# Second channel half of keys, queries and relative terms copied from tile to slot, channels in dimension-major order

### What is the reference?

```python
def _L1_conv_ref(x, w_qkv, b_qkv, w_proj, b_proj, rel_pos_h, rel_pos_w):
    B, H, W, C = x.shape                       # 8, 16, 16, 192
    nH, D = (NUM_HEADS, HEAD_DIM)              # 12, 16
    scale = D ** (-0.5)
    S = H * W
    qkv = x.reshape(B, S, C) @ w_qkv + b_qkv
    qkv = qkv.reshape(B, S, 3, nH, D).transpose(2, 0, 3, 1, 4)
    q, k, v = (qkv[0], qkv[1], qkv[2])
    attn = jnp.einsum('bnsd,bntd->bnst', q * scale, k)
    Rh = _gather_rel_pos(H, rel_pos_h)         # rel_pos[i - j + size - 1]
    Rw = _gather_rel_pos(W, rel_pos_w)
    r_q = q.reshape(B, nH, H, W, D)
    rel_h = jnp.einsum('bnhwc,hkc->bnhwk', r_q, Rh)
    rel_w = jnp.einsum('bnhwc,wkc->bnhwk', r_q, Rw)
    attn = (attn.reshape(B, nH, H, W, H, W) + rel_h[..., :, None] + rel_w[..., None, :]).reshape(B, nH, S, S)
    attn = jax.nn.softmax(attn, axis=-1)
    out = jnp.einsum('bnst,bntd->bnsd', attn, v)
    out = out.transpose(0, 2, 1, 3).reshape(B, H, W, C)
    return out @ w_proj + b_proj
...
    x = x + _L0_conv_ref(_gn(x), ...)
    x = x + _L1_conv_ref(_gn(x), ...)
    t = _to_tokens(x)
    t = t + _L2_attn_ref(_ln_t(t), ...)
    t = t + _L2_ffn_ref(_ln_t(t), ...)
    t = t + _L3_attn_ref(_ln_t(t), ...)
    t = t + _L3_ffn_ref(_ln_t(t), ...)
```

### Which lines change?

- The second half (`kc` 1) of the first two images is copied by DMA from its tiles straight into the slots; so are the second-half relative terms of the third image. What is still stored of that half are the tokens from the third image on (relative terms: from the fourth on).
- So that one tile of 96 partitions maps to 16 dimensions by 6 heads in the slot's order, the channels of queries, keys and relative terms lie in dimension-major order. ScalarE reorders the weights once (`wqk_raw` to `wqkv`), the bias is loaded in four pieces, the relative table is loaded once and replicated by VectorE (`rel_rep`), and a second mask (`mask6`) is made.
- The slots move in `arena`; to make room the values' tile holds 17 columns a head instead of 32, and the product writes 17 of 32 partitions, whose PSUM bank is cleared once.

```diff
--- before.py
+++ after.py
@@ -69,6 +69,7 @@
         avg6 = sb("avg6", [CH, CH])
         mask3 = sb("mask3", [CH, CH // 3])
         mask16 = sb("mask16", [CH, HC])
+        mask6 = sb("mask6", [CH, HC])
         mask9 = sb("mask9", [HC * KW, HC])
         onehot_h = sb("onehot_h", [IMG, S])
         onehot_w = sb("onehot_w", [IMG, S])
@@ -131,7 +132,9 @@
                 return tile
 
 
-        q_at, k_at = (10240, 19456, 22528), (16384, 13312, 25600)
+        V1_AT, V1_WIDE = 4096, D + 1
+        SLOTS_AT = V1_AT + NT * NH * V1_WIDE
+        q_at, k_at = ([SLOTS_AT + i * SLOT for i in order] for order in ((1, 0, 4), (3, 2, 5)))
         q_slot = [overlay(f"q_slot{i}", at, [KR + 2, NH, S], f32r) for i, at in enumerate(q_at)]
         k_slot = [overlay(f"k_slot{i}", at, [KR + 2, NH, S], f32r) for i, at in enumerate(k_at)]
 
@@ -177,7 +180,7 @@
             for at in ((0, 0), (1, 1), (2, 3), (3, 2), (4, 4), (5, 5), (6, 6), (7, 7)))
         q_low = view(9 * W, CH, [TOK])
         prob_t = view(0, P, [8, 2 * S])
-        v1 = view(W, P, [NT, NH, 32])
+        v1 = view(V1_AT, P, [NT, NH, V1_WIDE])
         raw = 5 * W
 
         def raw_view(parts, shape):
@@ -193,7 +196,9 @@
         gate_raw = raw_view(CH, [6, 3])
         gate_blk = raw_view(CH, [6, CH // 3, 3])
         zc_raw = raw_view(CH, [KC, C])
-        rel_raw = raw_view(REL, [2, HC, D])
+        rel_raw = raw_view(REL, [2, D])
+        rel_rep = raw_view(REL, [2, D, HC])
+        wqk_raw = raw_view(CH, [KC, 2 * C])
         pw_raw = raw_view(CH, [KC, D])
         pw_blk = raw_view(CH, [KC, HC, D])
         ak_raw = raw_view(HC * KW, [KC, D])
@@ -205,14 +210,13 @@
 
 
         SW = KC * NB * SP_
-        KERN_MORE = q_at[2] + SW + NT * NH * (KW + 2) - 7 * W
-        at = 7 * W + KERN_MORE
+        at = q_at[2] + SW + NT * NH * (KW + 2)
         taps = view(at, CH, [KC, SPREAD, S])
         qpad = view(at + KC * SPREAD * S, CH + 1, [KC, NB, SP_])
         catt = view(at + KC * SPREAD * S + SW, CH + 1, [KC, TOK])
 
         WIN = KW * C
-        windows = [view(at, P, [KW, C]) for at in (q_at[2], q_at[2] + WIN, k_at[0], q_at[1])]
+        windows = [view(at, P, [KW, C]) for at in (q_at[2], q_at[2] + WIN, k_at[0], k_at[1])]
         v_tok = view(q_at[2] + 2 * WIN, P, [2, OWN, C])
         osum = view(k_at[0] + WIN, P, [C])
         gsum = view(k_at[0] + WIN + C, P, [4, C])
...
@@ -332,6 +336,7 @@
                 eng.wait_ge(semaphore, count)
 
 
+        FIRST_LOADS, LOADS = (20, 20, 14), 10
         LEAD = NH
         SCORE_BANKS = (0, 1, 7)
         TAIL = 15
@@ -447,7 +452,7 @@
         loads.append((zc_b[:, :], vec_chunks("L0_conv_zc_b", 0, KC)))
         loads.append((zc_s[:, :], dap("L0_conv_scale", 0, [[0, CH], [1, 1]])))
         for i, name in enumerate(("L1_conv_rel_pos_h", "L1_conv_rel_pos_w")):
-            loads.append((rel_raw[:, i, :, :], dap(name, 0, [[D, REL], [0, HC], [1, D]])))
+            loads.append((rel_raw[:, i, :], dap(name, 0, [[D, REL], [1, D]])))
         for kc in range(KC):
             loads.append((pw_raw[:, kc, :],
                           A["L2_attn_pw_w"].rearrange("h o i -> (h o) i")[kc * CH:(kc + 1) * CH, :]))
@@ -457,8 +462,10 @@
         loads.append((rt_raw[:, :], A["L3_ffn_router_w"]))
         loads.append((dw_sb[:, :, :], A["L2_attn_dw_w"].rearrange("(k p) a n -> p k (a n)", p=CH)))
         loads.append((pw_b[:, :], vec_chunks("L2_attn_pw_b", 0, KC)))
-        loads.append((wqkv[0:CH, :, :], by_chunk("L1_conv_w_qkv")))
-        loads.append((bqk[:, :], vec_chunks("L1_conv_b_qkv", 0, 4)))
+        loads.append((wqk_raw[:, :, :], by_chunk("L1_conv_w_qkv")[:, :, 0:2 * C]))
+        loads.append((wqkv[0:CH, :, 2 * C:3 * C], by_chunk("L1_conv_w_qkv")[:, :, 2 * C:3 * C]))
+        for n in range(4):
+            loads.append((bqk[:, n:n + 1], dap("L1_conv_b_qkv", n * CH, [[1, D], [D, HC]])))
         for dst, name, off in ((wqkv[CH:CH + 1, 1, 2 * C:3 * C], "L1_conv_b_qkv", 2 * C),
                                (pt_t[CH:CH + 1, 1, :], "L2_attn_pt_b", 0),
                                (wv3[CH:CH + 1, 1, :], "L3_attn_b_attn", 2 * C)):
@@ -476,7 +483,7 @@
 
         prep = []
         for i in range(2):
-            prep.append((rel_raw[:, i, :, :].rearrange("p n d -> p (n d)"), REL, CH, rel_t[:, i, :]))
+            prep.append((rel_rep[:, i, :, :].rearrange("p d n -> p (d n)"), REL, CH, rel_t[:, i, :]))
         for i in range(6):
             prep.append((gate_blk[:, i, :, :].rearrange("p g i -> p (g i)"), CH, CH, gate_bd[:, i, :]))
         for kc in range(KC):
@@ -529,16 +536,15 @@
             for row in (0, PAD + S):
                 sp.dma_start(v_rows.rearrange("(b r) c -> b (r c)", r=SP_)[:, row * C:(row + PAD) * C], zeros).then_inc(v_padded, 16)
 
-            def rel_rows(name):
+            def by_half(name):
 
                 return scr[name].rearrange("(d k n) s -> k d n s", d=D, k=KC)
 
             def store(name, tile, kc, done, cols=slice(0, TOK)):
 
-                dst = rel_rows(name)[kc] if "rel" in name else scr[name][kc * CH:(kc + 1) * CH, :]
-                sp.dma_start(dst[..., cols], tile[:, cols]).then_inc(done, 16)
-
-            FIRST, REST = slice(0, 3 * S), slice(3 * S, TOK)
+                sp.dma_start(by_half(name)[kc][..., cols], tile[:, cols]).then_inc(done, 16)
+
+            FROM_2, FROM_3 = slice(2 * S, TOK), slice(3 * S, TOK)
 
             def part_rows(slot, j):
 
@@ -556,29 +562,26 @@
                 sp.dma_start(rows.bitcast(fp32).rearrange("p n (t s) -> p (n t) s", s=P),
                              ones[0:2, :].unsqueeze(1).to_broadcast([2, SLOT // P, P])).then_inc(done, 16)
 
-            def load_parts(b, slot, names, done):
+            Q_PARTS, K_PARTS = ("q_top", "q_low", "q_top"), ("k_top", "k_top", "k_low")
+            REL_PARTS = ("relh_top", "relw_top", "relh_low", "relw_low")
+
+            def load_parts(b, slot, names, first=0):
 
                 for j, name in enumerate(names):
-                    sp.dma_start(part_rows(slot, j),
-                                 scr[name][:, b * S:(b + 1) * S].rearrange("(n d) s -> d n s", d=D)).then_inc(done, 16)
-
-            Q_PARTS, K_PARTS = ("q_top", "q_low", "q_top"), ("k_top", "k_top", "k_low")
-
-            def load_biases(b):
-
-                for j, name in enumerate(("relh_top", "relw_top", "relh_low", "relw_low")):
-                    sp.dma_start(part_rows(q_slot[b % 3], 3 + j),
+                    sp.dma_start(part_rows(slot, first + j),
                                  scr[name][:, b * S:(b + 1) * S].rearrange("(d n) s -> d n s", d=D)).then_inc(att.loaded[b % 3], 16)
 
-            def load_keys(b):
-
-                load_parts(b, k_slot[b % 3], K_PARTS, att.loaded[b % 3])
-
-            def load_queries(b):
-
-                load_parts(b, q_slot[b % 3], Q_PARTS, att.loaded[b % 3])
-                load_biases(b)
-
+            def load_half(b, slot, kc, names, first=0):
+
+                for j, name in enumerate(names):
+                    sp.dma_start(part_rows(slot, first + j)[:, kc * HC:(kc + 1) * HC, :],
+                                 by_half(name)[kc][:, :, b * S:(b + 1) * S]).then_inc(att.loaded[b % 3], 16)
+
+            def copy_half(b, slot, kc, tiles, first=0):
+
+                for j, tile in enumerate(tiles):
+                    sp.dma_start(part_rows(slot, first + j)[:, kc * HC:(kc + 1) * HC, :],
+                                 tile[:, b * S:(b + 1) * S]).then_inc(att.loaded[b % 3], 16)
 
             sp.wait_ge(v_padded, 16 * 2)
             for j in range(4):
@@ -600,21 +603,14 @@
                 sp.wait_ge(q_low_ready, kc + 1)
                 store("q_low", q_low, kc, done)
 
-            def store_rel(kc, which, done, cols=slice(0, TOK)):
+            def store_rel(kc, which, done):
 
                 top, low, split = (relh_top, relh, relh_split) if which == "relh" else (relw_top, relw, relw_split)
                 for n, (part, tile) in enumerate((("top", top), ("low", low))):
                     sp.wait_ge(split, 2 * kc + n + 1)
-                    store(f"{which}_{part}", tile[kc], kc, done, cols)
-
-            def load_half(slot, kc, names, first=0):
-
-                heads = slice(kc * HC, (kc + 1) * HC)
-                for j, name in enumerate(names):
-                    src = rel_rows(name)[kc] if "rel" in name else scr[name][kc * CH:(kc + 1) * CH, :].rearrange("(n d) s -> d n s", d=D)
-                    sp.dma_start(part_rows(slot, first + j)[:, heads, :], src[:, :, 0:S]).then_inc(att.loaded[0], 16)
-
-            REL_PARTS = ("relh_top", "relw_top", "relh_low", "relw_low")
+                    store(f"{which}_{part}", tile[kc], kc, done)
+
+            BIASES = ((relh_top[1], relw_top[1], relh[1], relw[1]))
 
 
             store_q_top(0, a_stored)
@@ -627,37 +623,46 @@
             sp.wait_ge(a_stored, 16 * 5)
             sp.wait_ge(spread_ready, 16 * 4)
             load_constants(0)
-            load_half(k_slot[0], 0, K_PARTS)
```

(82 more changed lines are left out.)

### What did one profiled run look like?

The page is one execution under the profiler, slowest core; times in us unless marked ns, Lnnn a source line. Parts: engine busy times, 40 slices in busy tenths (PEclk is TensorE's granted clock), DMA queues, the critical chain, the costliest instruction groups (busy, mean ns, idle before and its releaser), DMA issues.

```text
span 588.6 us, 7221 instructions; the slowest of 8 cores (570.8 to 588.6 us)
## 1 busy us (share of the span) xinstructions
PE 424.2 (72%) x2449; PEld 303.0 (51%) x2449; DVE 390.3 (66%) x863; ACT 214.2 (36%) x443; POOL 150.7 (26%) x190
## 2 busy tenths in 40 slices
PE   2364969999158789889995879955535643766897
PEld 2231335569046556667674658745422243344797
DVE  3599564956065665777749487977886988764332
ACT  2132422122004545886676001000417870462322
POOL 4210023130003200144541853493600054100100
PEclk9666969798757998999998759996855858677599
DMA  4400001878895544441025306495000008500000
GB/s 120 100 1 1 1 0 55 277 214 268 196 224 196 136 135 114 126 125 49 2 94 190 135 0 183 148 265 150 1 1 0 1 0 215 161 0 1 1 1 14
DMA packets 39069, 57.37 MB, mean 97 GB/s; under 512 B 6658, under 2 KB 34408, under 8 KB 37624
## 3 DMA queue, kind: packets, MB, share of 16 engines
q1 hardware_dynamic: 38600, 56.71, 34.3%
q10 hardware_dynamic: 432, 0.20, 0.1%
HBM read 39.80 MB, written 14.40 MB: 92 GB/s over the span
## 4 chain that ended last, share of the span: by engine, by line
PE 41%; DVE 27%; DMA 10%; SPq 9%; ACT 5%; issue 4%; POOL 2%; ACTq 0%; DVEq 0%; POOLq 0%
DMA q_slot<-nmx_rows 4%; PE ps L1184 4%; PE ps L1424 3%; SPq L526 3%; PE ps L1115 3%; PE ps L1168 3%; PE ps L1077 3%; PE ps L1414 3%; PE ps L959 3%; PE ps L929 3%; DMA scr_relw_low<-arena 2%; PE ps L947 2%; DMA arena<-in_L_ffn_b_dram 2%; SPq L615 2%; DVE arena L2210 2%
## 5 line engine op out<-in xcount | busy, mean ns | idle before, releaser
L1770 DVE TENSOR_REDUCE nmx<-ps 128x2 f32<-128x512 f32 x96 | 63.6, 678 | 62.1 <-PE ps L929 62.1
L1448 ACT ACTIVATE arena<-ps 128x512 f32<-128x512 f32 x96 | 56.0, 588 | 52.8 <-PE ps L947 52.5
L929 PE MATMUL ps<-k_slot,q_slot 112*128 112x256 f32 x192 | 46.3, 335 | 17.2 <-DMA q_slot<-scr_relw_low 17.2
L947 PE MATMUL ps<-q_slot,k_slot 114*128 114x256 f32 x192 | 44.8, 319 | 10.4 <-DMA q_slot<-nmx_rows 9.6
L929 PEld LDWEIGHTS ps<-k_slot,q_slot 112*128 112x128 f32 x192 | 33.6, 216 | 25.8 <-issue 21.3
L947 PEld LDWEIGHTS ps<-q_slot,k_slot 114*128 114x128 f32 x192 | 31.0, 200 | 16.8 <-DMA q_slot<-nmx_rows 10.6
L1115 PE MATMUL ps<-arena,wqkv 96*96 96x512 f32 x64 | 34.5, 707 | 1.6 <-DVE arena L1866 1.6
L838 POOL TENSOR_TENSOR arena<-arena 96x256 f32<-96x256 f32 x30 | 20.8, 725 | 52.6 <-ACT arena L1573 52.6
L2069 DVE TENSOR_TENSOR arena<-arena 128x1728 f32<-128x1728 f32 x16 | 31.5, 1977 | 2.7 <-DMA arena<-v_rows 2.5
L959 PE MATMUL ps<-arena 128*32 128x256 f32 x384 | 29.0, 425 | 0.0
L1573 ACT ACTIVATE arena<-arena,dw_sb 96x256 f32<-96x256 f32 x60 | 26.6, 497 | 0.3 <-POOL arena L845 0.3
(11 more groups left out here) (331 smaller groups left out, 1007.9 us busy)
## 6 DMA issues: line engine op xcount, KB each, us to landing
arena<-v_rows SPq DMA_DIRECT2D x16, 864.0 KB, 7.4
k_slot<-scr_k_top SPq DMA_DIRECT2D x14, 192.0 KB, 3.7
q_slot<-scr_q_top SPq DMA_DIRECT2D x14, 192.0 KB, 5.3
k_slot<-arena SPq DMA_DIRECT2D x12, 192.0 KB
arena<-in_L_ffn_w_dram SPq DMA_DIRECT2D x1, 2304.0 KB, 13.2
res<-in_x_dram SPq DMA_DIRECT2D x4, 384.0 KB, 5.6
scr_q_top<-arena SPq DMA_DIRECT2D x2, 768.0 KB, 5.0
scr_k_top<-arena SPq DMA_DIRECT2D x2, 768.0 KB, 5.9
```

What stands on the lines that cost most here:

```text
L929: last = nc.tensor.matmul(ps[:, SCORE_BANKS[j % 3], st * S:(st + 1) * S], q[0:-2, st * P:(st + 1) * P], k[0:-2, :], start=True, stop=True)
L947: last = nc.tensor.matmul(ps[:, 2 + i % 2, tt * S:(tt + 1) * S], k[:, tt * P:(tt + 1) * P], q[:, :], start=True, stop=True)
L1448: nc.scalar.activation(probs[:, i % 8, :], ps[:, 2 + i % 2, :], ACT.Exp).then_inc(a.p_ready, 1)
L1770: vec.tensor_reduce(mine, ps[:, SCORE_BANKS[j % 3], :].rearrange("p (t s) -> p t s", s=S), AX, ALU.max, negate=True).then_inc(a.mx_ready, 1)
```

### How long did it take before?

| what | us |
|---|---|
| median of 3 runs | 588.96 (584.71 to 597.64) |
| profiled execution, its own time | 590.38 |
| its span, slowest core (core 1); all cores | 588.6; 570.8 to 588.6 |
| weight loads issued, SyncE's queue | 2.9 to 23.0 |
| projections of half 0, then half 1, then values, TensorE | 81.7 to 148.9 |
| last split of half 1 done, VectorE | 142.3 |
| loads of the first image's half 0 issued | 127.2 to 135.4 |
| loads of the first image's half 1 issued | 148.1 to 151.9 and 160.0 to 162.5 |
| first scores | 166.1 |
| issue to landing, median: store of 768 KB / of 480 KB | 5.0 to 8.0 / 7.0 to 7.8 |
| issue to landing, median: load of 192 KB / of 96 KB | 4.4 to 6.2 / 3.4 to 4.5 |
| busy share of the DMA engines, 132 to 152 / 152 to 166 | 82% / 90% |
| granted TensorE clock, 117 to 132 / 152 to 166 / 166 to 185 / 185 to 240 | 1.00 / 0.55 / 0.59 / 0.91 |

### What happened to the run time?

The kernel now needs 0.8% less time.

The changed kernel took 584.35 us (median of 20 runs, 581.63 to 589.86) against 590.9 us (median of 20 runs) for the kernel before. The ratio is 0.992, 95% interval 0.9894 to 0.9945: 0.8% faster, 3 to 6 us. Ratios, intervals and mean spans of cores leave out the runs in which one die of the chip ran slower at a lower clock; 584.35 divided by 0.992 gives 589.1 us as the time before that 584.35 compares with. The profiled execution took 582.97 us; its slowest core is core 7.

The account below looks back on a forecast made before the run. The prediction took the kernel to be bound by moving data where the change acts. It summed 589 us before, minus 7.5 of lead, plus 1.75 lost at the start, to about 583 us, range 574 to 589.

Parts of the forecast that it names:

- the lead left at the fourth image: Fourth image's loads land at about 201.5 us, against 209.1 wanted before; about 7.5 us of lead should reach the end.
- a loss at the start: Four more load issues at the start, the replication and the second mask were charged with 1.5 to 2 us.
- First scores at 153: First scores of the attention start near 153 us instead of 166, so 13 us come free there.
- Third image at 183: Third image, behind four 576 KB stores landed at about 166 and 19 transfers, arrives at about 183 us; wanted at 179.

### Why was the prediction right?

It said 583 us, 6 us faster, and the kernel took 584.35 us, 0.8% or 3 to 6 us faster. The mechanism was right: an earlier start of the attention that is then mostly eaten by waits for later images. Two terms of the sum were missed, the lead left at the fourth image (too large by about 3 us) and a loss at the start (1.75 us that did not come). They erred in opposite directions, so that the total came out so close is partly luck.

**Main cause.** The change copies the first two images' second half of the channels from tile to slot instead of storing it to DRAM and loading it back, and the first scores of the attention start 14.7 us earlier: 151.4 us instead of 166.1 in the median core. Most of that is eaten by waits for the third and fourth images, whose slots still depend on stores of the second half. TensorE then stands idle 11.1 us (mean of the cores) in front of their scores, 8.8 of it in front of the third image's, and about 4 us reach the end. The run that shows it: with the first scores held back to 158.1 us and nothing else changed, the ratio to the kernel before was 0.9936, against 0.9924 for the change measured beside it, 0.7 us apart. Half of the head start was worth about 1 us, 3 at most by the intervals. With only the later slot loads left out, the third image's wait of 8.6 us stayed as it was.

**First scores at 153: 151.4.** The prediction counted 39 transfers at about 0.63 us in SyncE's queue up to the first image's last copy; that copy's issue ended at about 149.7 us, not 148.4. The rest of the difference is the landing: a 96 KB copy with both ends in SBUF took 2.2 us, against the 4 us that were set for it.

**Third image at 183: 180.3 to 185.4.** It waits for four stores of the second half and 19 transfers behind them. The stores landed by 167.4 (166 was said), the transfers followed, and TensorE was released at 183.5 on core 7, the slowest core. It was ready for that image at about 174, not 179, so the wait was 9.5 us rather than 4. This does not move the end: it is the arrival that counts.

**Fourth image at 201.5, the lead of 7.5 us: missed.** The fourth image was to start 7.5 us ahead of the 209.1 us of before, and that lead was to reach the end. The term that was too small is the landing of its loads: 5 us were set for the last one, and it took 5.9 to 9.3 us on the eight cores. On the slowest core that load was issued at 196.25 (196 was said) and took 9.3 us. The fifth image's loads followed at 197.63, and the DMA engines were 99% busy:

```profile
197.00:206.00 9.00, 0.66 (x5) 0.46 (x4) 2.40 (x4) 1.49 (x4) 2.17 (x2) 0.69 0.99 219
```

(core 7 of the changed kernel: us, busy time and count of TensorE's matmuls, its weight loads, VectorE, ScalarE and GpSimd, granted clock, DMA share, GB/s). So that image started at 205.6 instead of 201.5, 3.5 us ahead of the 209.1 of before on the slowest cores; over all cores 4.5 us were left at the last scores. In the median core the loads had landed at 202.9, only 1.4 us later than said; there TensorE itself came to the image late, behind the wait for VectorE described below. Whether the later loads slow the transfer in front of them was not isolated. On the two cores where the fifth image's loads left before 198 us the last load took 7.5 and 9.3 us, on the six where they left after 202 us 5.9 to 7.4; in a repeat of the same kernel it was 6.1 to 8.1 and 5.4 to 6.8.

**1.75 us lost at the start: missed.** Four more weight loads, a copy and a second mask were charged with this. Nothing was lost: the first projections start at 81.4 us against 81.3. The last load was issued at 22.50 us instead of 22.57. The four pieces of the bias took 2.58 us of the queue. The relative tables are now 31 by 16 elements each instead of 31 by 96, and the issue of the second table and of the load behind it fell from 2.12 and 1.48 us to 0.35 and 0.37. Before, and then with the change:

```profile
10.08 2.12 SPq L526 DMA_DIRECT2D arena<-in_L_conv_rel_pos_w_dram  x1
12.23 1.48 SPq L526 DMA_DIRECT2D arena<-in_L_attn_pw_w_dram  x1
```

```profile
10.17 0.35 SPq L533 DMA_DIRECT2D arena<-in_L_conv_rel_pos_w_dram  x1
10.56 0.37 SPq L533 DMA_DIRECT2D arena<-in_L_attn_pw_w_dram  x1
...
15.26 2.58 SPq L533 DMA_DIRECT2D bqk<-in_L_conv_b_qkv_dram  x4
```

The sum was 589 - 7.5 + 1.75; the measured terms are about 589.1 - 4.5 + 0, with the lead taken at the last scores (291.4 to 286.9 in the median core).

**What the prediction did not see: the maxima.** Each group of four heads sends the maxima of its scores, 8 KB, by ScalarE's DMA queue into the slot before the second set of scores, the turned ones, may start. This transfer shares the DMA engines with 1.9 MB of slot loads per image. Taking the load waits away therefore frees less than their size. Without any store of the second half, the waits for loads went from 12.3 to 0.1 us, those for the maxima from 3.1 to 12.4 us, and the ratio only from 0.9924 to 0.990, with intervals that overlap. With the loads of images four to eight left out as well the maxima's waits fell to 4.7 us and the ratio to 0.9687. The Trainium skill, "DMA: Bandwidth & Descriptors", section on queues, rings and completion order, says that each DMA engine takes turns between the queues it has work for, a packet at a time. The trace agrees in so far as a transfer on another queue is not free of the bulk: its waits come and go with the slot loads.

**VectorE behind GpSimd.** The prediction did not count this one either. GpSimd has a side task, preparing tiles for a later block, that starts when the last store of the second half has landed: at 188.7 to 191.7 us with the change, at 181.9 (core 5) and 186.4 us (core 1) before. Its memset of 1 by 4096 elements takes 3.51 us. VectorE's instruction that splits the maxima takes 0.17 us in most places, but 2.85 to 3.06 us on the six cores where it starts beside that memset, and both end together, on core 5 at 198.0:

```profile
194.46 3.51 POOL L826 MEMSET arena<- 1x4096 f32 x1
195.14 2.85 DVE L1790 TENSOR_SCALAR nmx_parts<-nmx 128x8 int32<-128x8 int32 x1
198.25 0.28 PE L944 MATMUL ps<-ident,nmx_parts 128*16 128x128 f32 x1 [2.08 <-DVE nmx_parts L1792]
```

Before, the same instruction took 1.45 us at most there. The six cores reach the fourth image late, wait little for its loads, and have their last scores at 283.7 to 288.7 us; the two cores without this wait have the long wait for the loads, and their last scores at 285.4 and 288.8. So the two waits stand in for one another. No run took the side task alone out of the way.

**What a wait costs beyond itself.** Behind the 9.49 us wait on core 7 the next pairs of score matmuls take 0.77 and 0.63 us, and 0.40 us again from 188 us on: the lower level of the clock, 1.2 GHz, and then 2.4 (mean granted clock 0.63 from 174 to 184 us, 0.89 from 184 to 197). The same shows in the run without any store of the second half, behind a wait of 3.20 us for the maxima, where the mean granted clock of ten microseconds was 0.67 on that core and 1.00 on a core that waited 1.56 us. The Trainium skill, "TensorE: Matmul & The Clock Gate", part 1, says that the lower clock is the resting state and that activity releases it; the rows agree.

**The spread of the cores.** The metric is the slowest of eight. Before, the sixth image's loads left between 214.8 and 226.9 us, and the cores that had waited longest for their maxima were the latest (3.0 us of such waits on the core at 214.8, 9.1 us on the core at 226.9); with the change between 216.8 and 221.7. The mean core gained 2.9 us (579.6 to 576.7), the mean slowest core 4.5 us (585.1 to 580.6), the mean fastest core half a microsecond (573.1 to 572.6). A fast core of before had lost less to the maxima and meets the loads earlier. That the common wait for loads evens the cores out is a reading of these numbers; no run isolated it.

### What carries over to other kernels?

When the first of several items is sent ahead on a faster way, the gain is what the first item that still takes the old way lets through: count the issues, landings and stores in front of that one, and look at what its earlier release sets against it in the same queue. Ask also what other engines start on the same release, here GpSimd's memset beside VectorE. A long transfer released earlier is also moved under other transfers; before crediting the wait it removes, find the small round trips that TensorE hangs on in that stretch, and leave the bulk out once to see what it costs in all (here a ratio of 0.9924 became 0.9813).

### What did the runs show of the hardware?

- A copy of 96 KB from 96 partitions to 16 partitions by 6 heads, in pieces of 1 KB, took 2.2 us from issue to landing with both ends in SBUF, beside 2.5 to 2.8 us for the same size from DRAM in the same stretch (140 to 156 us, DMA engines 52% busy, 154 GB/s). From 170 to 184 us, with stores of 480 KB behind it in the queue, it was 2.9 us beside 3.5 to 4.1. Before the change, loads of 96 KB took 3.4 to 4.5 us with stores of 768 KB in the queue.
- The transfer of 8 KB for the maxima held TensorE up for 6.4 us in one place with the slot loads beside it, and showed no wait in the timelines once they were gone.
- A VectorE instruction on 128 by 8 int32 elements took 0.17 us in most places and 2.85 to 3.06 us where it started during a GpSimd memset of 3.51 us; it ended when the memset ended.
